# Gate folded into the output projection's weights, and the MLP's gate rows moved past the boundary behind each attention, in a two-layer transformer on eight cores

**Trace summary.** How to read it: one execution, slowest core, us unless ns; L and a number is a source line. 1 busy time by engine, 2 the same in 40 slices (tenths; PEclk the granted TensorE clock), 3 DMA queues, 4 the chain that set the end, 5 groups by cost and what they waited for, 6 DMA issues and landing times.

```text
span 484.0 us, 6161 instructions; the slowest of 8 cores (479.2 to 484.0 us)
## 1 busy us (share of the span) xinstructions
PE 446.7 (92%) x2267; PEld 297.6 (61%) x2267; DVE 277.0 (57%) x359; ACT 200.2 (41%) x328; POOL 119.6 (25%) x119
## 2 busy tenths in 40 slices
PE   2879999999997999999999897989999789999996
PEld 0657663333465888888758674434336468888874
DVE  1267846757565954633545768786765266514225
ACT  1361135567526533423274234565673464102000
POOL 4230005113222500200137689642422100000000
PEclk9979999999999999999989989799999999999999
DMA  7778912536306193142052052366432624300002
GB/s 207 240 223 230 207 54 65 131 80 186 130 17 246 27 283 132 40 171 87 1 195 88 1 130 52 82 146 203 91 93 84 180 82 149 111 1 0 1 0 87
DMA packets 30806, 54.86 MB, mean 113 GB/s; under 512 B 3685, under 2 KB 4965, under 8 KB 30778
## 3 DMA queue, kind: packets, MB, share of 16 engines
q1 hardware_dynamic: 29770, 54.40, 39.5%
q10 hardware_dynamic: 1008, 0.08, 0.2%
HBM read 40.71 MB, written 1.05 MB: 86 GB/s over the span
## 4 chain that ended last, share of the span: by engine, by line
PE 67%; issue 14%; DVE 7%; ACT 4%; POOL 4%; POOLq 3%; DVEq 1%; ACTq 0%
PE psum L618 9%; PE psum L619 9%; PE psum L620 8%; PE psum L780 6%; PE psum L770 5%; PE psum L788 5%; PE psum L752 4%; DVE row_max L1119 3%; PE psum L644 3%; PE psum L646 3%; PE psum L645 3%; POOL sinv L1184 2%; PE psum L690 2%; PE psum L803 2%; PE psum L804 2%
## 5 line engine op out<-in xcount | busy, mean ns | idle before, releaser
L1119 DVE TENSOR_REDUCE row_max<-psum 128x2 f32<-128x1024 f32 x64 | 75.0, 1216 | 19.5 <-PE psum L752 19.5
L963 ACT ACTIVATE probs<-psum 128x512 f32<-128x512 f32 x128 | 66.1, 605 | 38.7 <-PE psum L770 38.7
L618 PE MATMUL psum<-h_high,w_high 128*128 128x512 f32 (+1 forms) x176 | 69.8, 397 | 3.0 <-DVE h_low L1095 3.0
L619 PE MATMUL psum<-h_low,w_high 128*128 128x512 f32 (+1 forms) x176 | 68.7, 390 | 0.0
L620 PE MATMUL psum<-h_high,w_low 128*128 128x512 f32 (+1 forms) x176 | 68.7, 390 | 0.0
L644 PE MATMUL psum<-stacks,qk 128*128 128x512 f32 (+1 forms) x108 | 42.4, 392 | 0.2 <-DVE stacks L476 0.2
L646 PE MATMUL psum<-stacks,qk 128*128 128x512 f32 (+1 forms) x108 | 42.1, 389 | 0.0
L645 PE MATMUL psum<-stacks,qk 128*128 128x512 f32 (+1 forms) x108 | 42.1, 389 | 0.0
L618 PEld LDWEIGHTS psum<-h_high,w_high 128*128 128x128 f32 (+1 forms) x176 | 32.7, 186 | 12.9 <-issue 4.0
L770 PE MATMUL psum<-stacks 98*128 98x512 f32 x128 | 40.2, 433 | 0.3 <-DVE row_max L1119 0.2
L770 PEld LDWEIGHTS psum<-stacks 98*128 98x128 f32 x128 | 22.1, 192 | 24.9 <-issue 14.8
(11 more groups left out here) (141 smaller groups left out, 737.9 us busy)
## 6 DMA issues: line engine op xcount, KB each, us to landing
raw<-in_mod SPq DMA_DIRECT2D x12, 1024.0 KB, 5.2
stacks<-qk SPq DMA_DIRECT2D x96, 128.0 KB, 2.4
raw<-in_a SPq DMA_DIRECT2D x6, 1024.0 KB, 6.7
raw<-in_down SPq DMA_DIRECT2D x6, 1024.0 KB, 6.5
raw<-in_qk SPq DMA_DIRECT2D x3, 1024.0 KB, 11.1
raw<-in_v SPq DMA_DIRECT2D x2, 1024.0 KB, 6.9
raw<-in_proj SPq DMA_DIRECT2D x2, 1024.0 KB, 7.9
raw<-in_g SPq DMA_DIRECT2D x2, 1024.0 KB, 5.2
```

The source lines that it names most:

```text
L618: pe.matmul(target, sh, mh, start=(i == 0), stop=False)
L619: pe.matmul(target, sh, ml, start=False, stop=False)
L963: act.activation(probs[:, kt % 2, h, :], bank[b], ACT.Exp, scale=SCALE).then_inc(*exped.post((l, g, kt, h)))
L1119: dve.tensor_reduce(row_max[:, g % 2, heads, qt], psum[:, b:b + 2, :], AX.X, ALU.max).then_inc(*max_read.post((l, g, qt, pair)))
```

**Starting point.**

| what | before |
|---|---|
| time, median of 3 | 486.48 us |
| the profiled execution: time, span of the slowest core | 486.05 us, 484.0 us |
| busy: PE, DVE, ACT, POOL | 92%, 57%, 41%, 25% |
| boundary behind the attention of layer 0 | 140.8 to 153.2 us |
| boundary behind the attention of layer 1 | 376.8 to 389.6 us |
| GpSimd, low split of 128x2048 (L476) | 2 times, mean 4744 ns |
| GpSimd around the first group of layer 0: end of "bias", next work | 79.6 us, 93.7 us |
| GpSimd around the first group of layer 1: end of rope, next work | 310.9 us, 318.0 us |
| TensorE's granted clock from 131 to 160 and 366 to 396 us | 1.00 |

**Computes.**

```python
mod = silu(c) @ w_ada + b_ada
shift_msa, scale_msa, gate_msa, shift_mlp, scale_mlp, gate_mlp = split(mod, 6, axis=1)
h = ln(x) * (1 + scale_msa) + shift_msa
...                                     # q, k, v, softmax attention -> o
o = o @ w_proj + b_proj
x = x + gate_msa * o
h2 = ln(x) * (1 + scale_mlp) + shift_mlp
m = gelu(h2 @ w_fc1 + b_fc1) @ w_fc2 + b_fc2
x = x + gate_mlp * m
```

**Modification.** GpSimd multiplies the projection's raw weights by the gate row, in place, before they are split ("fold"): in layer 0 in the last step of group 0, in layer 1 in the first step of group 1, with the high and low splits of these weights moved behind it and the "bias" step beside it. The updates behind both attentions are then a single addition of the product to x. In stages 0 and 2 the order of the steps is new: the third modulation row (the MLP gate's) is made after the last turn, copied after the modulation, and its mod_out and the gate's addition come after the MLP's chunk 1 (layer 0) or 0 (layer 1). The number of occupy transposes there goes from 3 to 2 before the last turn and 4 behind it. Stage 1 keeps its order; its gate goes to another bank.

```diff
--- before.py
+++ after.py
@@ -134,18 +134,24 @@
             ("update", stage), ("stats", n), ("apply", n), ("turn", n)))
         rows = [("mod_rows", l, j, b + i) for i, j in enumerate((shift, scale, gate_of))]
         copies = [("mod_copy", *r[1:]) for r in rows]
-        outs = [("mod_out", l, shift, b + 3), ("mod_out", l, scale, b), ("mod_out", l, gate_of, b + 1)]
+        outs = [("mod_out", l, shift, b + 3), ("mod_out", l, scale, b)]
+        gate_steps = [("mod_out", l, gate_of, b + 3), ("gate", l, gate_of)]
         if stage == 1:
 
             s = [product[0], update[0], product[1], stats[0], update[1], product[2], apply[0], stats[1], update[2], turn[0],
                  product[3], apply[1], stats[2], turn[1], rows[0], rows[1], update[3], stats[3], apply[2], copies[0], turn[2],
-                 outs[0], copies[1], rows[2], outs[1], copies[2], ("occupy", 2, b + 2), apply[3], turn[3], outs[2],
+                 outs[0], copies[1], rows[2], outs[1], copies[2], ("occupy", 2, b + 2), apply[3], turn[3], gate_steps[0],
                  ("occupy", 3, b)]
+            return s + entry(n) + gate_steps[1:], []
         else:
-            s = [*product, update[0], stats[0], update[1], stats[1], update[2], apply[0], copies[0], turn[0], rows[0], rows[1],
-                 stats[2], update[3], apply[1], turn[1], outs[0], copies[1], apply[2], stats[3], turn[2], outs[1], rows[2],
-                 copies[2], apply[3], turn[3], outs[2], ("occupy", 3, b + 2)]
-        return s + [("whole", n)] + [("modulate", n, c) for c in range(DC)] + [("gate", l, gate_of)]
+            s = [*product, update[0], stats[0], update[1], stats[1], apply[0], update[2], apply[1], stats[2], turn[0],
+                 rows[0], copies[0], update[3], turn[1], rows[1], stats[3], apply[2], copies[1], outs[0], turn[2],
+                 outs[1], apply[3], ("occupy", 2, b + 2), turn[3], rows[2], ("occupy", 4, b)]
+        return s + entry(n) + [copies[2]], gate_steps
+
+    def entry(n):
+
+        return [("whole", n)] + [("modulate", n, c) for c in range(DC)]
 
     def products(l, ring):
 
@@ -161,7 +167,7 @@
           ("mod_out", 0, SHIFT_MSA, 6), ("turn", 0, 1), ("occupy", 2, 7), ("turn", 0, 2), ("turn", 0, 3), ("occupy", 2, 7),
           ("mod_rows", 0, SCALE_MSA, 5), ("mod_copy", 0, SCALE_MSA, 5), ("mod_out", 0, SCALE_MSA, 7),
           ("chunk", FIRST, 2, "act"), ("chunk", FIRST, 3, "act"), ("split", FIRST, "chunks"), ("occupy", 9, 4)]
-    s += [("whole", 0)] + [("modulate", 0, c) for c in range(DC)]
+    s += entry(0)
     for l in range(2):
 
         ring = iter([4, 5, 6, 7] * 8)
@@ -178,7 +184,7 @@
             pairs = {(g, kt): [("max", l, g + 2, kt, 1)] for g in range(2) for kt in range(TT)}
             extras = {(1, 2): [("rows", l, 2, 0)], (2, 1): [("rows", l, 3, 0), ("split", ("proj", 0, 0), "dve", "dve")],
                       (2, 2): [("split", ("a", 0, 0), "dve", "dve")], (3, 0): [("split", ("a", 0, 1), "dve", "dve")],
-                      (0, 3): [("stack", l, 2)], (1, 3): [("stack", l, 3)]}
+                      (0, 3): [("stack", l, 2), ("fold", ("proj", 0, 0))], (1, 3): [("stack", l, 3)]}
         else:
             s += [("ones",), ("gate_in", 3)] + [("high", ("v", 1, 0), c) for c in range(DC)]
             ring = iter([4, 5, 6, 7] * 8)
@@ -187,7 +193,7 @@
             def Q(half, t):
                 return [("Q", half, t, next(ring)), ("square", half, t)]
 
-            s += Q(0, 0) + Q(0, 1) + [("rms", 0, 0), ("split", ("v", 1, 0), "parts", "dve")] + Q(0, 2)
+            s += Q(0, 0) + Q(0, 1) + gate_steps + [("rms", 0, 0), ("split", ("v", 1, 0), "parts", "dve")] + Q(0, 2)
             s += [("rms", 0, 1), ("rope", 0, 0), ("rms", 0, 2)] + Q(0, 3) + [("rope", 0, 1), ("rms", 0, 3)] + Q(1, 0) + [("rope", 0, 2)]
             s += [Q(1, t)[0] for t in range(1, TT)] + [("rope", 0, 3), ("rms", 1, 0), ("square", 1, 1)]
             s += [("occupy", 14, 4), q(0), k(0), ("stack", l, 0), ("rms", 1, 1), ("square", 1, 2), v(0), maximum(0, 0), v(1), ("rms", 1, 2),
@@ -205,9 +211,9 @@
                      (0, 3): [maximum(2, 1)], (1, 0): [pair(2, 2, 1)], (1, 1): [pair(2, 3, 1)], (1, 2): [pair(3, 0, 0)],
                      (1, 3): [maximum(3, 1)], (2, 0): [pair(3, 2, 1)], (2, 1): [pair(3, 3, 1)], (2, 2): [("rows", l, 3, 0)]}
             proj_high = [("high", ("proj", 1, 0), c) for c in range(DC)]
-            extras = {(1, 3): [("bias", 2)], (0, 0): proj_high[0:1], (0, 1): proj_high[1:2], (0, 2): [("stack", l, 2)],
-                      (0, 3): proj_high[2:4] + [("split", ("proj", 1, 0), "parts", "pool")],
-                      (1, 2): [("load", NAT_PIECE)], (2, 0): [("stack", l, 3)],
+            extras = {(0, 2): [("stack", l, 2)], (1, 0): [("fold", ("proj", 1, 0)), ("bias", 2)], (1, 1): proj_high[0:1],
+                      (1, 2): [("load", NAT_PIECE)] + proj_high[1:2],
+                      (1, 3): proj_high[2:4] + [("split", ("proj", 1, 0), "parts", "pool")], (2, 0): [("stack", l, 3)],
                       (2, 3): [("split", ("a", 1, 0), "dve", "dve")], (3, 0): [("split", ("g", 1, 0), "dve", "dve")]}
 
         for g in range(NG):
@@ -230,8 +236,9 @@
         s += [("values", l, NG - 1, TT - 1), ("sums", l, NG - 1, TT - 1), ("o_copy", l, NG - 1)]
         s += [("inverse", l, NG - 1), ("scale", l, NG - 1), ("o_split", l, NG - 1)]
 
-        s += tail(2 * l, [("proj", l, 0, 0, DC - 1), ("proj", l, 1, 0, DC - 1), ("proj", l, 0, DC - 1, DC),
+        t, gate_steps = tail(2 * l, [("proj", l, 0, 0, DC - 1), ("proj", l, 1, 0, DC - 1), ("proj", l, 0, DC - 1, DC),
                           ("proj", l, 1, DC - 1, DC), ("proj", l, 2, 0, DC), ("proj", l, 3, 0, DC)])
+        s += t
 
         if l == 0:
             s += [("bias", 1), ("bias_in", 2), ("gate_in", 2)]
@@ -242,6 +249,8 @@
                       7: [("down", 1, 2), ("g", 1, 2)], 10: [("rest", 1, 0)]}
         for j in range(CHUNKS[l]):
             s += [(up, l, j) for up in ("a", "g")[:l + 1]]
+            if j == 1 - l:
+                s += gate_steps
             if (l, j) == (0, 8):
                 s += [("angles",)]
             if LAG <= j < LAST[l] + LAG:
@@ -251,7 +260,8 @@
             s += [("down", l, j)]
         last = [("last", l, t) for t in range(TT)]
         if l == 0:
-            s += tail(1, last)
+            t, gate_steps = tail(1, last)
+            s += t
         else:
             for t in range(TT):
                 s += [last[t], ("update", 3, t)]
@@ -399,7 +409,7 @@
         o_ready = {"dve": signal("o_ready_dve"), "pool": signal("o_ready_pool")}
         o_scaled = {"dve": signal("o_scaled_dve"), "pool": signal("o_scaled_pool")}
         acc_read, hid_ready, gated = signal("acc_read"), signal("hid_ready"), signal("gated")
-        x_done = signal("x_done")
+        x_done, folded = signal("x_done"), signal("folded")
         sum_ready, reduced, trig_ready = signal("sum_ready"), signal("reduced"), signal("trig_ready")
         roped = {"dve": signal("roped_dve"), "pool": signal("roped_pool")}
 
@@ -454,7 +464,7 @@
 
         def split_high(engine, copy, p, *function):
 
-            engine.wait_ge(*raw_in[raw_slot(p)].at(p))
+            engine.wait_ge(*(folded.at(p) if p[0] == "proj" else raw_in[raw_slot(p)].at(p)))
             if slot_before(p):
                 engine.wait_ge(*used(slot_before(p)))
             if p in DOWNS and p[2] == 0:
@@ -796,7 +806,7 @@
                             wait_split(pe, p)
                         pe.wait_ge(*o_ready[o_engine(c1 - 1)].at((l, c1 - 1)))
                     if c0 == 0:
-                        banks.claim(pe, acc_bank(0, t), acc_read, (2 * l, t))
+                        banks.claim(pe, acc_bank(0, t), x_done, (2 * l, t))
                     _, wh, wl = views(p)
                     for c in range(c0, c1):
                         oh, ol = h_high[:, c, t * P:(t + 1) * P], h_low[:, c, t * P:(t + 1) * P]
@@ -886,7 +896,7 @@
 
                     p, c = step[1:]
                     if c == 0:
-                        act.wait_ge(*raw_in[raw_slot(p)].at(p))
+                        act.wait_ge(*(folded.at(p) if p[0] == "proj" else raw_in[raw_slot(p)].at(p)))
                         act.wait_ge(*used(slot_before(p)))
                     src, high, _ = views(p)
                     ins = act.activation(high[:, c, :], src[:, c, :], ACT.Copy)
@@ -1171,6 +1181,10 @@
                         dve.wait_ge(*last_done.at((s // 2, t)))
                     if s < 3 and t == 0:
                         dve.wait_ge(*biased.at(s))
+                    if s % 2 == 0:
+                        dve.tensor_tensor(x[:, t, :], bank[acc_bank(s, t)], x[:, t, :], ALU.add
+                                          ).then_inc(*x_done.post((s, t)))
+                        continue
                     dve.tensor_tensor(fulls[t], bank[acc_bank(s, t)], gate[:, s % 2, :], ALU.mult
                                       ).then_inc(*acc_read.post((s, t)))
                     dve.drain()
@@ -1253,6 +1267,13 @@
```

(7 more changed lines are left out.)

**After the run.** New time over old: 1.0211, so slower.

| | before | after |
|---|---|---|
| time, median of 5 | 486.26 us | 495.99 us |
| ratio after / before, 95% interval | | 1.0211 (1.0188 to 1.0234) |
| span of the profiled execution, slowest core | 484.0 us | 496.1 us |

The change makes the kernel slower by about 2.1%, some 10 us, where 4 us less were forecast. One of the five executions of the changed kernel was disturbed (516.99 us) and is not in the ratio.

The account below looks back on a forecast made before the run. TensorE was taken to wait at the boundaries for short links between the other engines. Gains of 2.8 and 3.2 us, 6.0 less 2.0, gave 4.0 us faster, 482.5 us; 482.7 with something kept for small waits, range 481.3 to 485.2.

Parts of the forecast that it names:

- the fold at about 5 us on GpSimd: Both layers: multiplying projection weights by the gate takes about 5 us, fits GpSimd's idle stretches, and was counted as nothing.
- the copies of layer 1's weights: Layer 1's attention: the weight copies move from group 0 to group 1 and should be even.
- this crowding: Layer 1, groups 0 and 1: GpSimd and ScalarE crowded, an o-scale or stack late; about 487.6 us, slower 0.06.
- the length of the boundaries: Projection's end to last turn's end: about 6.0 us, mostly TensorE's own work, giving back 2.8 us (layer 0), 3.2 (layer 1).
- the update's lost second pass: Updates behind attention: each loses a 0.69 us pass and its drain; last tile's statistics come about 2 us sooner.
- the third row product moved behind the last turn: Both boundaries: this 1.04 us of TensorE work moves into the hole in which h is modulated.
- Spreading the MLP's gate by TensorE (mod_out): MLP of each layer: 1.02 us moves from a hole into saturated work, 2.0 us back in all.
- the sum: Whole kernel: 6.0 us gained at the boundaries less 2.0 lost in the MLP, so 4.0 us faster, 482.5 us.

**Why the prediction was wrong.**

The forecast was 4.0 us faster; the kernel became 2.1% slower (ratio 1.0211, 1.0188 to 1.0234).

**The main cause** is the gate's fold into layer 1's projection weights, by its place in the schedule: it makes two waits that were not there, and both were forecast at zero. With both removed and the fold kept the kernel takes 480.54 us (0.9895 of before, 0.9874 to 0.9916); with layer 1's fold undone it takes 481.34 us (0.9907, 0.9886 to 0.9928). So everything else in the change, layer 0's fold included, is worth about 4.5 us of gain, and layer 1's fold cost about 15 us as it was placed (1.0211 against 0.9907). Layer 0's fold was never undone by itself, so its own worth is open.

**The step that failed: the forecast put the fold at about 5 us on GpSimd, found an idle stretch of GpSimd for it in both layers, and therefore counted nothing for it.** Its length was right, 4.71 us. In layer 1, though, idle on GpSimd was not free. The idle stretch began just where VectorE was multiplying the last rotary tile in SBUF, the tile that TensorE transposes next. While the fold ran, a VectorE multiplication of 128x256 took 4.75 us instead of 0.42, and beside the bias step, moved up directly behind the fold, two operations on 128x512 took 1.59 instead of 0.69. TensorE waited 6.7 us once instead of 0.3. From 310 to 320 us its granted clock was 0.54 and in the next 10 us 0.77, where before it was 1.00 in both. On the slowest core the whole stretch, from GpSimd's last rotary tile to its scaling of group 0's output, grew from 20.98 to 30.24 us. Making the fold wait for VectorE's tile, and nothing else, brought this stretch back to 20.9 to 21.0 us on every core and the time to 488.91 us. The profile before had the warning: the first of these two multiplications took 1.36 us and the second 0.42, and only the first ran beside a GpSimd operation.

The Trainium skill, page "SBUF — State Buffer", section "SBUF: two separate sides", says that a VectorE operation with two SBUF inputs and a GpSimd operation that reads SBUF contend for one shared pair of ports, an exclusive lock that whichever starts first holds for its whole instruction. The trace agrees: the fold started 0.2 us ahead of the multiplication, which ended 0.3 us after the fold did, while two row maxima that VectorE read from PSUM beside layer 0's fold took their usual 2.36 us.

**A second step that failed: the forecast counted the copies of layer 1's weights, which move from group 0 to group 1, as even.** It did not ask who waits for the low split that moves with them. That split ran on GpSimd from 318.0 to 322.6 us in the trace before and from 341.7 to 346.3 us in the one after. The load that reuses its slot waits for it inside SyncE's queue, and 12 transfers stand behind that load; they lay out the queries and keys of attention group 3 (the "stacks"). These transfers were issued 8.3 us later relative to GpSimd's scaling of group 1's output, the last of them took 8.55 us to land on the slowest core, and TensorE waited 2.5 to 7.8 us for them, depending on the core; on the slowest core this stretch, from the low split of group 1's output to the scaling of group 2's, grew from 4.90 to 14.55 us. With the stacks issued ahead of the load and nothing else changed, the kernel took 487.86 us and the wait was gone on all cores.

The forecast did name this crowding, a late stack included, as the strongest way against it, and gave slower a chance of 0.06. It priced it at about 5 us of attention time (487.6 against 482.5 us); removing both collisions gave back about 15 us (a ratio of 0.9895 against 1.0211).

**Right: the length of the boundaries.** Six microseconds from the projection's end to the last turn were forecast; in layer 0 it was 6.01 us, and in layer 1 modulation began after 6.08 us. Counted to the MLP matmul that waits for the second chunk of h, the boundaries gained 2.8 and 3.1 us.

**Right in size, wrong in its reason for layer 1.** The forecast put the gain down in part to the update's lost second pass. With layer 1's fold undone, and so with that pass back, its boundary was just as short, 9.65 us against 9.64. There the gain came from the new order of the steps alone; how it divides between the tiles' normalisation ahead of the copies and the third row product moved behind the last turn was not measured.

**A term counted too high.** Spreading the MLP's gate by TensorE (mod_out), moved into the MLP, was counted at 1.0 us a layer. In layer 1 the stretch from the boundary to the end grew by 0.8 us; in layer 0, from the boundary to GpSimd's last rotary tile in layer 1, core 1 became no longer (151.3 to 151.2 us). That agrees with the kernel with both collisions removed having gained about 5 us, 1 more than the sum; what hid it in layer 0 was not looked into.

**What to carry to other kernels.**

An idle stretch of GpSimd can be counted as free only if VectorE has no work on two SBUF operands there that another engine waits for: lay the timelines of both engines side by side before an operation of several microseconds is put in. When a step moves later, follow everything that waits for its result, down to transfers that merely stand behind a waiting load in the same queue; here the order of two issues was worth 7.6 us, more than the whole change was forecast to gain. And undo the parts of a change one by one: here the reordered steps earned all that layer 1's boundary gained, and the operation meant to shorten it earned nothing there.

**What was not expected of the hardware.**

A 128x256 VectorE multiplication of 0.42 us alone took 4.75 us beside a 4.71 us GpSimd multiplication: it did not slow down in proportion, it lasted until the other was over.

TensorE's wait of 6.7 us cost 9.3 us in all on the slowest core (the stretch from GpSimd's last rotary tile to its scaling of group 0's output), and a good part of the rest goes with the granted clock. In the kernel with only the stacks issued first, two cores show it (core 0, then core 4):

```profile
315.00:320.00 5.00, 4.48 (x27) 1.98 (x26) 4.16 (x5) 2.56 (x5) 1.69 (x2) 0.88 0.37 84
...
315.00:320.00 5.00, 4.81 (x18) 1.78 (x20) 3.72 (x5) 2.44 (x5) 1.42 (x2) 0.50 0.36 79
```

The third figure from the right is the granted clock. Both cores waited 6.6 to 6.7 us, and both were at 0.50 (1.2 GHz) from 310 to 315 us. Then the one was at 0.88 and, from 320 us, at 1.00, and the same stretch took 27.95 us there; the other stayed at 0.50 until 320 us and was at 0.76 in the next 5 us, and its stretch took 30.19 us. All eight cores of that kernel fall on one of the two sides, four at about 27.9 us and four at 30.2 us. So beside the same wait it cost 2.2 us more when the clock came back later; why it did on some cores is not shown.
